# Two-layer attention and expert kernel: the output product, second layer norm, transposes and router logits in one pipeline instead of two blocks

## The edit

The two blocks become one. Each engine walks through the same numbered steps: at step b TensorE multiplies batch b, and transposes batch b - 5 (LAG). The scales of the layer norm are computed for a group of four batches as soon as its last product is added, and the group's logits are computed one step after its last batch is transposed. The ring of attended values has four buffers instead of two, the transposes have three PSUM buffers instead of two, and the transposed rows are kept for two groups instead of all. x and the normalised rows are stored group by group, and the zero rows are stored after the load of batch 4. All four parts of x are requested before the load of batch 4. The work of each engine in products, splits and transposes is the same. The diff is cut to its core.

```diff
     CG = 4
     NG = NB // CG
+    LAG = CG + 1
+    O_RING = 4
+    XP = 3
+    STEPS = NB + LAG + 2
...
+        yp = [st.ps(f"yp{i}", [P, D]) for i in range(2)]
+        xp = [st.ps(f"xp{i}", [P, DC, P]) for i in range(XP)]
+        lp = [st.ps(f"lp{i}", [P, CG * NQ]) for i in range(2)]
+        tp = st.ps("tp", [P, NB, E])
...
+        def of_group(g):
+            return slice(g * CG, (g + 1) * CG)
+
+        def xt_at(b):
+            return (slice(None), b // CG % 2, slice(None), slice(b % CG * NQ, (b % CG + 1) * NQ))
+
+        def group_at(n):
+
+            return n // CG if 0 <= n < NB and n % CG == CG - 1 else None
+
+        with nc.Block() as block:
+            @block.sync
+            def _(sp):
+                rows = lambda t, g: t[0:NT, 0:D].rearrange("(b p) d -> p b d", p=NQ)[:, of_group(g)]
+
+                def load(b):
+                    if b >= O_RING:
+                        sp.wait_ge(o_lo_done, b - O_RING + 1)
+                    sp.dma_start(o_raw[:, b % O_RING], attended[:, b]).then_inc(o_in[b % O_RING], 16)
+
+                load(0)
+                load(1)
+                sp.dma_start(bo_all[:], bo.partition_broadcast(NQ)).then_inc(b_in, 16)
+                for g in range(NG):
+                    sp.dma_start(x_all[:, of_group(g)], x_rows.rearrange("(b p) d -> p b d", p=NQ)[:, of_group(g)]).then_inc(x_in[g], 16)
+                    if g < 2:
+                        load(2 + g)
+                sp.dma_start(g_raw[:], wg.rearrange("(c p) n -> p c n", p=P)).then_inc(g_in, 16)
+                sp.dma_start(bg[:], bg_cols).then_inc(g_in, 16)
+                for b in range(NB):
+                    if b + O_RING < NB:
+                        load(b + O_RING)
+                    if b == 0:
+                        sp.wait_ge(zeroed, 1)
+                        for r in range(SLOT_MAX // NQ):
+                            at = slice(NT + r * NQ, NT + (r + 1) * NQ)
+                            sp.dma_start(acc[at, :], zero[:, 0:D]).then_inc(stored, 16)
+                            sp.dma_start(table[at, :], zero[:]).then_inc(stored, 16)
+                    if b % CG == CG - 1:
+                        g = b // CG
+                        sp.wait_ge(y_read, CG * (g + 1))
+                        sp.dma_start(rows(acc, g), x_all[:, of_group(g)]).then_inc(stored, 16)
+                        if not gated:
+                            sp.wait_ge(xn_ready, CG * (g + 1))
+                            sp.dma_start(rows(table, g), xn[:, of_group(g)]).then_inc(stored, 16)
+                sp.wait_ge(g_in, 32)
...
+                def split_high(b):
+                    act.wait_ge(o_in[b % O_RING], b // O_RING * 16 + 16)
+                    if b >= O_RING:
+                        act.wait_ge(y_done, b - O_RING + 1)
+                    nc.scalar.activation(o_hi[:, b % O_RING], o_raw[:, b % O_RING], ACT.Copy).then_inc(o_hi_done, 1)
+
+                def root(g):
+                    act.wait_ge(var_ready, g + 1)
+                    nc.scalar.activation(std[:, of_group(g)], veps[:, of_group(g)], ACT.Sqrt).then_inc(std_ready, 1)
+
+                def turned_high(b):
+                    act.wait_ge(xt_done, b + 1)
+                    nc.scalar.activation(xt_hi[xt_at(b)], xp[b % XP][:, :, 0:NQ], ACT.Copy).then_inc(xt_hi_done, 1)
+
+                split_high(0)
+                split_high(1)
+                for b in range(STEPS):
+                    if b + 2 < NB:
+                        split_high(b + 2)
+                    if group_at(b) is not None:
+                        root(group_at(b))
+                    if 0 <= b - LAG < NB:
+                        turned_high(b - LAG)
...
+                def split_low(b):
+                    dve.wait_ge(o_hi_done, b + 1)
+                    nc.vector.tensor_tensor(o_lo[:, b % O_RING], o_raw[:, b % O_RING], f32(o_hi[:, b % O_RING]),
+                                            ALU.subtract).then_inc(o_lo_done, 1)
+
+                def add(b):
+                    dve.wait_ge(x_biased, b // 2 + 1)
+                    dve.wait_ge(y_done, b + 1)
+                    nc.vector.tensor_tensor(x_all[:, b], yp[b % 2][0:NQ, :], x_all[:, b], ALU.add).then_inc(y_read, 1)
+                    dve.wait_ge(y_read, b + 1)
+                    row_stats(nc, stats, x_all, b).then_inc(stats_done, 1)
+
+                def normalise(g):
+
+                    of = of_group(g)
+                    dve.wait_ge(stats_done, CG * (g + 1))
+                    for b in range(g * CG, (g + 1) * CG):
+                        ins = nc.vector.bn_aggr(moments[:, b, :], stats[:, b, :])
+                    chain.link(ins)
+                    nc.vector.tensor_scalar(veps[:, of], moments[:, of, 1], EPS, None, ALU.add).then_inc(var_ready, 1)
+                    dve.wait_ge(std_ready, g + 1)
+                    chain.link(nc.vector.reciprocal(rstd[:, of], std[:, of]))
+                    chain.link(nc.vector.tensor_tensor(newton[:, of], rstd[:, of], rstd[:, of], ALU.mult))
+                    chain.link(nc.vector.tensor_tensor(newton[:, of], newton[:, of], veps[:, of], ALU.mult))
+                    chain.link(nc.vector.tensor_scalar(newton[:, of], newton[:, of], -0.5, 1.5, ALU.mult, ALU.add))
+                    chain.link(nc.vector.tensor_tensor(rstd[:, of], rstd[:, of], newton[:, of], ALU.mult))
+                    for b in range(g * CG, (g + 1) * CG):
+                        nc.vector.tensor_scalar(xn[:, b], x_all[:, b], moments[:, b, 0:1], rstd[:, b:b + 1],
                                                 ALU.subtract, ALU.mult).then_inc(xn_ready, 1)
-                        if b:
-                            split_low(b - 1)
-                    split_low(NB - 1)
-                    dve.wait_ge(xn_ready, NB)
-                    nc.vector.memset(total[:], 0.0).then_inc(rows_ready, 1)
-                    for g in range(NG):
+
+                def turned_low(b):
+                    dve.wait_ge(xt_hi_done, b + 1)
+                    nc.vector.tensor_tensor(xt_lo[xt_at(b)], xp[b % XP][:, :, 0:NQ], f32(xt_hi[xt_at(b)]),
+                                            ALU.subtract).then_inc(xt_lo_done, 1)
+
+                split_low(0)
+                split_low(1)
+                for b in range(STEPS):
+                    if b < NB:
+                        add(b)
+                    if b + 2 < NB:
+                        split_low(b + 2)
+                    if group_at(b) is not None:
+                        normalise(group_at(b))
+                    if 0 <= b - LAG < NB:
+                        turned_low(b - LAG)
+                    if group_at(b - LAG - 1) is not None:
+                        g = group_at(b - LAG - 1)
                         dve.wait_ge(l_done, g + 1)
+                        if g == 0:
+                            dve.wait_ge(g_in, 32)
                         nc.vector.tensor_scalar(logits_t[:, g * CG * NQ:(g + 1) * CG * NQ], lp[g % 2][:], bg[:, 0:1], None,
                                                 ALU.add).then_inc(l_copied, 1)
...
+            @block.tensor
+            def _(pe):
+                for b in range(STEPS):
+                    if b < NB:
+                        pe.wait_ge(o_lo_done, b + 1)
                         if b >= 2:
-                            pe.wait_ge(xt_lo_done, b - 1)
+                            pe.wait_ge(y_read, b - 1)
+                        at = b % O_RING
+                        product(nc, yp[b % 2][0:NQ, :], [
+                            ((o_hi[:, at, t], o_lo[:, at, t]), (w_hi[:, t], w_lo[:, t])) for t in range(T)
+                        ]).then_inc(y_done, 1)
+                    n = b - LAG
+                    if 0 <= n < NB:
+                        pe.wait_ge(xn_ready, n + 1)
+                        if n >= XP:
+                            pe.wait_ge(xt_lo_done, n - XP + 1)
                         for c in range(DC):
-                            last = nc.tensor.transpose(xp[b % 2][:, c, 0:NQ], xn[:, b, c * P:(c + 1) * P],
-                                                       ident[0:NQ, 0:NQ])
+                            last = nc.tensor.transpose(xp[n % XP][:, c, 0:NQ], xn[:, n, c * P:(c + 1) * P], ident[0:NQ, 0:NQ])
                         last.then_inc(xt_done, 1)
-                    for g in range(NG):
+                    if group_at(n - 1) is not None:
+                        g = group_at(n - 1)
+                        if g == 0:
+                            pe.wait_ge(g_lo_done, 1)
                         pe.wait_ge(xt_lo_done, CG * (g + 1))
                         if g >= 2:
                             pe.wait_ge(l_copied, g - 1)
-                        cols = slice(g * CG * NQ, (g + 1) * CG * NQ)
-                        product(nc, lp[g % 2][:], [((g_hi[:, c], g_lo[:, c]), (xt_hi[:, c, cols], xt_lo[:, c, cols]))
+                        product(nc, lp[g % 2][:], [((g_hi[:, c], g_lo[:, c]), (xt_hi[:, g % 2, c], xt_lo[:, g % 2, c]))
```

(141 more changed lines are left out.)

## The computation

```python
x = x + L0_xattn(layernorm(x), ctx, ctx)        # 16 x 100 tokens of 512, 722 context rows, 16 heads
x = x + L0_ffn(layernorm(x))                    # each of 8 experts takes its best 400 tokens
x = x + L1_xattn(layernorm(x), ctx)
x = x + L1_ffn(layernorm(x))                    # each token goes to its best expert of 8

# end of xattn, and the start of ffn, which is the stage changed here:
x      = x + attended @ Wo.T + bo               # attended: 1024 wide in layer 0, 512 in layer 1
xt     = layernorm(x)
logits = xt @ Wg                                # (1600, 8); layer 1 adds a bias
# layer 0: gates = sigmoid(logits), top 400 tokens of each expert; layer 1: softmax, argmax of each token
```

## The kernel as it stood

| what | value |
|---|---|
| measured time, median of 3 | 4095.63 us (4093.77 to 4099.96) |
| profiled execution | 4087.65 us |
| its span | 4085.9 us |
| PE busy | 3687.8 us (90%) |
| DVE busy | 2525.8 us (62%) |
| ACT busy | 2020.1 us (49%) |
| POOL busy | 261.4 us (6%) |
| mean granted clock of TensorE | 0.941 |
| DMA | 467.06 MB, mean 114 GB/s |

### One profiled run, no edit

The page is one execution under the profiler, slowest core; times in us unless marked ns, Lnnn a source line. Parts: engine busy times, 40 slices in busy tenths (PEclk is TensorE's granted clock), DMA queues, the critical chain, the costliest instruction groups (busy, mean ns, idle before and its releaser), DMA issues. The chain is left out here.

```text
span 4085.9 us, 58963 instructions
## 1 busy us (share of the span) xinstructions
PE 3687.8 (90%) x22074; PEld 3398.7 (83%) x22074; DVE 2525.8 (62%) x5028; ACT 2020.1 (49%) x4025; POOL 261.4 (6%) x215
## 2 busy tenths in 40 slices
PE   6899999999999999893799999579999999998757
PEld 6799999989999999762799999569999999997545
DVE  5377777666666666547444444337777777776555
ACT  3455555555555555411344454236666666655133
POOL 0000000000000000020021121000000000000235
PEclk9899999999999999895899999789999999997768
DMA  5544444444443434132444444332323233221454
GB/s 173 166 140 150 154 143 147 145 132 115 130 117 109 113 109 114 51 104 73 141 124 144 128 126 121 110 117 87 99 69 98 72 96 98 68 71 28 111 156 124
DMA packets 275604, 467.06 MB, mean 114 GB/s; under 512 B 49105, under 2 KB 185425, under 8 KB 263033
## 3 DMA queue, kind: packets, MB, share of 16 engines
q1 hardware_dynamic: 262264, 443.43, 35.4%
q0 software_dynamic: 13056, 19.86, 2.7%
HBM read 290.35 MB, written 101.76 MB: 96 GB/s over the span
## 5 line engine op out<-in xcount | busy, mean ns | idle before, releaser
L68 PE MATMUL a_up<-c_hi,weights 128*128 128x362 f32 (+1 forms) x3072 | 861.6, 335 | 19.0 <-DVE a_k_low L914 19.0
L856 ACT ACTIVATE a_probs<-a_sc,a_neg_max 100x722 f32<-100x722 f32 x501 | 432.7, 864 | 679.2 <-DVE a_neg_max L940 679.0
L68 PE MATMUL a_up<-weights,c_hi 128*121 128x512 f32 x2304 | 725.0, 396 | 0.0
L68 PEld LDWEIGHTS a_up<-c_hi,weights 128*128 128x128 f32 x3072 | 558.8, 190 | 20.5 <-DVE a_k_low L914 19.9
L68 PE MATMUL a_up<-c_lo,weights 128*128 128x362 f32 (+1 forms) x1536 | 505.2, 329 | 0.0
L68 PEld LDWEIGHTS a_up<-weights,c_hi 128*121 128x121 f32 x2304 | 423.0, 184 | 90.4
L68 PE MATMUL a_up<-weights,c_lo 128*121 128x512 f32 x1152 | 475.6, 413 | 13.7 <-PEq L108 12.0
L940 DVE TENSOR_REDUCE a_neg_max<-a_sc 100x1 f32<-100x722 f32 x501 | 452.5, 903 | 47.3 <-PE a_sc L784 47.0
L840 ACT ACTIVATE a_kx<-a_up,a_bk 128x362 fp32r<-128x362 f32 (+1 forms) x768 | 387.2, 560 | 147.4 <-PE a_up L68 147.1
L947 DVE TENSOR_TENSOR a_pt<-a_tp,a_pt 121x600 fp32r<-121x600 f32 x512 | 397.8, 777 | 59.7 <-ACT a_pt L862 51.0
L792 PE MATMUL a_tp<-ident,a_probs 100*121 100x100 f32 x3072 | 413.8, 272 | 13.6 <-DVE a_probs L932 13.6
(11 more groups left out here) (273 smaller groups left out, 6249.7 us busy)
## 6 DMA issues: line engine op xcount, KB each, us to landing
f_w_raw<-in_L_w SPq DMA_DIRECT2D x80, 1024.0 KB
c_hi<-ctx_parts SPq DMA_DIRECT2D x32, 1452.0 KB, 6.9
c_lo<-ctx_parts SPq DMA_DIRECT2D x32, 1452.0 KB, 11.7
a_q_in<-queries SPq DMA_DIRECT2D x512, 50.0 KB, 2.2
c_raw<-in_ctx_t SPq DMA_DIRECT2D x16, 1452.0 KB, 6.8
ctx_parts<-c_hi SPq DMA_DIRECT2D x16, 1452.0 KB, 5.0
ctx_parts<-c_lo SPq DMA_DIRECT2D x16, 1452.0 KB, 8.8
a_kx<-a_k_low SPq DMA_DIRECT2D x256, 90.5 KB, 2.2
```

Of the source, the lines that this page charges most:

```text
L68: last = nc.tensor.matmul(out, w, m, start=(first and n == 0), stop=(final and n == len(todo) - 1))
L856: nc.scalar.activation(probs[:, k % 2, 0:NK].rearrange("p (a n) -> p a n", a=2), scores_at(k, last)[0:NQ, :, 0:KH], ACT.Exp, bias=neg_max[ ...
```

## Measured

Change in run time: +0.26%.

The kernel takes 4107.56 us (median of 16 runs, 4098.7 to 4120.85), beside 4097.41 us for the kernel before in the same runs: the ratio is 1.0026, with an interval of 1.0019 to 1.0033. It is 10 us slower. Forecast were 4083 us, with a range of 4068 to 4098.

A forecast was written before the change was run, and what follows sets the result against it. The prediction took TensorE to bound layer 0's products and VectorE to become layer 1's bound. Tail savings less longer products and later loads gave -7 and -6 us, together -13 us: 4083 us, range 4068 to 4098.

The forecast's parts named there:

- The tail: Each layer, last product to logits: 38.4 us in layer 0 falls to about 18, so 20 us less per layer.
- The longer products: Products lengthen: layer 0 by 10 us plus about 3 for loads, layer 1 by some 12 plus 2.
- transposes and logits: Layer 0, TensorE-bound product: about eleven batches of transposes and two groups of logits lengthen it by 10 us.
- VectorE's additional work: Layer 1: three quarters of 14 us transposes stage, normalisation in four chains, make VectorE the bound: some 12 us more.
- the wait for x with its bias: Layer 1 products: VectorE already waits 10.3 us for x with its bias.
- The late load of batch 4: Load of batch 4 queues behind all of x, about 3 us in layer 0; later loads cost 2 in layer 1.
- The named danger: Zero stores ahead of batch 5's load: if both layers' products wait 12 us more, time is about 4107 us.

The follow-up runs named there:

- both edits: Kernel after the change, with router weights split behind all but the last GpSimd bias additions' step and the old load order: 4087.63 us, ratio to before 0.9975.

## Afterwards

### Why the prediction was wrong

The forecast was 13 us less than before; measured were 10 us more. The main cause of the slowdown is a collision of GpSimd with VectorE at the start of the stage, once in each layer. The change puts the split of the router weights on GpSimd ahead of most of the bias additions. GpSimd waits for those weights (13.2 us in layer 0, 11.1 in layer 1), and its last six additions then run at 1779.7 to 1795.3, just when VectorE computes the scales of the first group, which the change had brought forward. With that one split moved behind the additions, and nothing else changed, the kernel took 4089.1 us instead of 4107.6, against 4097 before: 18.4 us faster than the change as it was made, and 0.13% faster than the kernel before (ratio 0.9987, 0.9978 to 0.9996; the medians are 8 us apart).

The Trainium skill, SBUF — State Buffer, section "Who interferes with whom", says that VectorE and GpSimd share one pair of ports as an exclusive lock, taken by a VectorE operation with two SBUF inputs or in a two-port mode, while one that has at most one SBUF input outside these modes is left alone. The trace agrees: during the additions the two products of four columns with two SBUF inputs took 1.88 and 2.32 us instead of 0.16, and each ended 0.03 us behind the end of one of GpSimd's additions; the add that reads PSUM and SBUF took 0.68 us (0.69 elsewhere) and the reciprocal 0.18 as ever. Two operations with one SBUF input and constants were slowed as well (1.96 and 2.28 us); the trace doesn't tell their mode.

Point by point:

- **The tail.** Forecast was that the stretch from the last product to the logits falls from 38.4 us to about 18, so 20 us less in each layer. It went from 38.1 to 19.0 and from 38.0 to 18.8 us. This term held, though one part of it was miscounted: it had one group of logits behind the last product, and two of the four are computed there.
- **The longer products.** Forecast were 13 us more in layer 0 (10 for transposes and logits, 3 for a late load) and 14 in layer 1 (12 for VectorE's additional work, 2 for loads). Measured were 23.4 and 29.4 us. This is the term that failed. The second half of the batches, where GpSimd is idle, grew by 8.1 and 14.1 us, where the added work on TensorE and VectorE had been put at 10 and 12 us for the whole stretch. The first half grew by 15.3 us in both layers, though the layers differ by a factor of two in their products. With the split of the router weights moved behind the additions it grew by 7.7 and 3.5 us, the second half by the same 8.1 and 14.1, and the whole product stretch by 15.8 and 17.5 us, 2.8 and 3.5 us above the forecast.
- **The step that failed.** The sum took VectorE's work at the price it had in the second block, where GpSimd was idle. Moved in among the products, it ran beside the bias additions: the first group's scales and rows took 11.5 and 13.5 us instead of 3.8, which makes 17.4 us, near the 18.4 that the moved split gave back. The trace before had the sign of it: a split of 128 by 800 took 3.25 us at 1762.18, while GpSimd was adding, and 0.97 us at 1828.35. The prediction also read the wait for x with its bias as a wait only, and did not follow GpSimd's own order, in which the router weights now stood in front.
- **The late load of batch 4.** It was priced at 5 us for both layers. It is real: batch 4 was split 31.4 us behind the first load in layer 0 (25.0 before) and 27.1 in layer 1 (24.6 before). Giving it its old place in the queue, with the router weights left as they were, brought the split to 26.3 and 24.3 us and left the time at 4107.5 us, so on top of the collision it cost nothing measurable. Its price without the collision stays open. With only the router weights moved TensorE still stood idle for 4.5 and 3.8 us ahead of the product of batch 4 (0 and 1.8 before), which is of the size that was forecast. The kernel with both edits took 4087.6 us, not to be told from 4089.1, but in its trace batch 4 came no sooner in layer 0 (31.4 us), so it doesn't settle this.
- **The named danger**, the zero stores ahead of the load of batch 5, at 4107 us. The time came out there by luck, not for this reason: with these stores moved to the end the kernel took 4109.4 us, and the add of batch 4 came no sooner.
- **What remains.** With the router weights moved the two stages are 5 us shorter in the traces than before, where 13 were forecast; the products are 6 us longer than forecast and the tails gain 1.7 us less. The whole kernel gained 5 (by the ratio) to 8 us (by the medians). In the traces the part from the logits of layer 0 to the first load of layer 1 is 2 to 3 us longer with every form of the change (1914.7 to 1915.9 us against 1913.0), and the part ahead of the first stage, which no edit touches, varies by 5 us from one profile to another, so these few us can't be shared out. Why the middle part is longer was not tried.

### What to carry to other kernels

When work moves to another time, its price must be taken from rows in which the same neighbours run, not from the place it leaves. A chain of tiny dependent VectorE operations is bad company for GpSimd's long additions: here each slowed link ended only when one whole GpSimd addition had ended. And in a pipeline the order on an engine off the critical path counts as well: one operation that waits for a late transfer, put ahead of work that is ready, can move all of it to a worse moment.

### What the runs showed of the hardware

An operation on 100 by 4 elements took 2.3 us instead of 0.16 beside GpSimd additions of 2.3 to 2.4 us each, link after link: two in a row in layer 0 and three in layer 1. In layer 0 the four slowed links ended at 1788.33, 1790.70, 1793.05 and 1795.37, and GpSimd's additions there at 1788.31, 1790.67, 1793.02 and 1795.33. GpSimd paid nothing beside these links: the three additions that met nothing else took 2.34 to 2.41 us, as elsewhere (median 2.40 us with the router weights split last). It paid some 0.75 us in each of two additions (3.13 and 3.16 us) that met VectorE's splits of 128 by 800. VectorE came free 0.7 to 2.1 us after GpSimd's last addition in the kernels with the router weights split early, though the first group was begun 29.7 to 38.8 us behind the first load. The operations that kept their time beside GpSimd were the reciprocal (0.18 us), the moments of four batches (0.37 us), the row statistics (0.69 us) and the add with one input in PSUM (0.68 us).
